# Bilinear feature interaction on one core: x replicated through DRAM by DMA in fp32, e spread into PSUM, six tables looked up by one-hot rows

**Trace summary.** The page is one execution under the profiler, slowest core; times in us unless marked ns, Lnnn a source line. Parts: engine busy times, 40 slices in busy tenths (PEclk is TensorE's granted clock), DMA queues, the critical chain, the costliest instruction groups (busy, mean ns, idle before and its releaser), DMA issues.

```text
span 303.3 us, 4779 instructions
## 1 busy us (share of the span) xinstructions
PE 253.6 (84%) x1829; PEld 146.7 (48%) x1829; DVE 164.3 (54%) x232; ACT 119.2 (39%) x173; POOL 204.2 (67%) x196
## 2 busy tenths in 40 slices
PE   0049999986989979983999599949996799989995
PEld 0015466532456646551566356524654366646564
DVE  3349669599389509820586048702980097408800
ACT  3404248430675354440653165324532335423022
POOL 4877668777777778777777777777777787720000
PEclk9999999998799999996799869996999589999999
DMA  6949951000300030002100030003000000000000
GB/s 194 211 151 247 188 167 53 6 7 8 92 5 9 9 93 4 9 7 49 50 7 7 9 90 6 7 7 93 4 7 7 7 4 7 9 3 0 0 2 1
DMA packets 12882, 13.89 MB, mean 46 GB/s; under 512 B 5956, under 2 KB 9684, under 8 KB 12616
## 3 DMA queue, kind: packets, MB, share of 16 engines
q1 hardware_dynamic: 6696, 12.15, 14.3%
q0 software_dynamic: 6144, 1.59, 5.7%
q10 hardware_dynamic: 32, 0.01, 0.0%
HBM read 13.71 MB, written 0.02 MB: 45 GB/s over the span
## 4 chain that ended last, share of the span: by engine, by line
POOL 57%; issue 18%; DMA 12%; PE 10%; SPq 1%; ACT 1%; POOLq 1%; DVE 0%; ACTq 0%
POOL e_nat L302 57%; DMA ids<-in_ids_dram 9%; PE sc L658 2%; PE sc L666 2%; PE zp L642 2%; SPq L266 1%; DMA idx<-idx_flat 1%; PE xr L617 1%; DMA e_nat<-in_tbl_dram,ids 1%; PE sc L674 1%; PE sc L605 1%; DMA idx_flat<-in_small_ids_dram 1%; PE sc L654 0%; POOLq L96 0%; PE xr L620 0%
## 5 line engine op out<-in xcount | busy, mean ns | idle before, releaser
L302 POOL DMA_INDIRECT e_nat<-in_tbl_dram,ids x192 | 204.0, 1062 | 63.8 <-issue 61.4
L541 DVE TENSOR_TENSOR prod<-xr,e_rep 128x512 f32<-128x512 f32 x160 | 98.2, 680 | 26.3 <-ACT e_rep L378 15.3
L466 DVE TENSOR_TENSOR x_rest<-x_in,x_parts 128x1248 f32<-128x1248 f32 x8 | 18.2, 2274 | 72.5 <-ACT x_parts L312 72.5
L384 ACT ACTIVATE x_t<-sc 117x1024 bf16<-117x1024 bf16 x32 | 32.7, 1023 | 52.5 <-PE sc L579 52.2
L716 PE MATMUL xr<-prod,small_parts 125*64 125x512 bf16 x136 | 27.1, 404 | 19.6 <-DVE prod L514 19.2
L617 PE MATMUL xr<-x_t,const_b 117*128 117x512 bf16 x128 | 40.1, 397 | 3.4 <-DVE prod L541 2.5
L642 PE MATMUL zp<-prod,c 128*32 128x256 f32 x640 | 39.4, 392 | 0.0
L658 PE MATMUL sc<-z,w 128*128 128x256 f32 x128 | 36.2, 405 | 0.0
L666 PE MATMUL sc<-h,w 128*128 128x256 f32 x128 | 31.3, 387 | 0.1
L514 DVE TENSOR_SCALAR prod<-idx,const 125x2048 bf16<-125x2048 f16 x34 | 23.8, 754 | 12.0 <-DMA idx<-idx 8.8
L642 PEld LDWEIGHTS zp<-prod,c 128*32 128x32 f32 x640 | 19.6, 112 | 14.8 <-issue 4.1
(11 more groups left out here) (70 smaller groups left out, 202.9 us busy)
## 6 DMA issues: line engine op xcount, KB each, us to landing
x_in<-in_r_x_dram SPq DMA_DIRECT2D x8, 624.0 KB, 4.8
e_nat<-in_tbl_dram,ids POOLq DMA_INDIRECT x192
idx<-idx SPq DMA_DIRECT2D x4, 500.0 KB
dense_w<-n_dense_and_weights_dram SPq DMA_DIRECT2D x1, 1536.0 KB, 22.6
sel_a<-in_sel_a_dram SPq DMA_DIRECT2D x1, 1280.0 KB, 17.1
w<-in_W_top_z_dram SPq DMA_DIRECT2D x1, 512.0 KB, 13.9
w<-in_W_top_dram SPq DMA_DIRECT2D x1, 512.0 KB, 21.1
small<-in_alpha_and_tables_dram SPq DMA_DIRECT2D x1, 312.0 KB, 3.2
```

The source lines that it names most:

```text
L302: nc.gpsimd.indirect_dma_start(e_nat[u][:, j, n * D:(n + 1) * D], None, T[f"tbl_{t}"], bass.IndirectOffsetOnAxis(ap=ids[u][:, j, t:t + 1], ...
L384: nc.scalar.activation(dst, src, ACT.Copy).then_inc(free, 1)
L541: nc.vector.tensor_tensor(prod[:, b, :].rearrange("p (a n) -> p a n", a=2), xr[k][:].rearrange("p (a n) -> p a n", a=2), e_rep[:, c:c + 1, ...
```

**Starting point.**

- measured, median of 3: 307.39 us
- profiled execution, span: 303.3 us
- TensorE (PE) busy: 253.6 us, 84%
- GpSimd (POOL) busy: 204.2 us, 67%
- VectorE (DVE) busy: 164.3 us, 54%
- ScalarE (ACT) busy: 119.2 us, 39%
- moved by DMA: 13.89 MB, mean 46 GB/s
- mean granted TensorE clock: 0.931 of full speed

**Computes.**

```python
# B = 2048 samples, 16 tables of width 16, x0 is (2048, 39, 16)
e = jnp.stack([tbl_0[ids[:, 0]], ..., tbl_15[ids[:, 15]]], axis=1)      # (2048, 16, 16)

def rec(xl, x0, w, alpha, hv):                                          # xl = e
    b, s, d = xl.shape                                                  # s = 16, d = 16
    f = x0.shape[1]                                                     # f = 39
    A = jnp.repeat(x0, s, axis=1)
    Bm = jnp.repeat(xl, f, axis=2).reshape(b, s * f, d)
    return jnp.einsum('bnh,bnd,nk,khd,kd->bkh', A, Bm, alpha, w, hv[..., 0])

z = rec(e, r_x0, L0_rec_w, L0_rec_alpha, L0_rec_hv).reshape(2048, -1)   # (2048, 256)
h = jnp.concatenate([z, dense_ctx], axis=1)                             # (2048, 272)
h = jnp.maximum(h @ W_top1 + b_top1, 0.0)                               # 512 wide
h = jnp.maximum(h @ W_top2 + b_top2, 0.0)                               # 256 wide
y = h @ W_top3                                                          # (2048, 1)
```

**Patch.**

- x is loaded as it lies, transposed on TensorE in fp32 (10 transposes a step instead of 32 in bf16 after a split), copied by ScalarE to SBUF, stored to a buffer in DRAM, and loaded from there with each row repeated to 8 partitions: per step 128 x 4096, 128 x 4096 and 128 x 2048 floats, 5.2 MB, double buffered. The split and the spreading matmuls of x are gone.
- e is spread into three PSUM banks and VectorE reads it there; it multiplies in place in 5 instructions a step of 128 x 2048 elements, where there were 20 of 128 x 512.
- Tables 4 and 5 join the tables looked up by one-hot rows: 54 chunks instead of 34. 10 tables are gathered, 160 gathers instead of 192. All of e has a buffer of its own, so no gather waits for a buffer.
- The dense context's term of the first layer is fp32, not split bf16; the last layer has its weights stationary; every engine's program is unrolled; the weights W_top1 and W_top2 are loaded only once the one-hot rows are used up, since they share their space. The 20 KB x 128 of x's odd buffers hold the one-hot indices and alpha's tables first.

```diff
-DENSE_PAIRS = [(0, 1), (9, 15)]
+DENSE_PAIRS = [(0, 1), (4, 5), (9, 15)]
-GATHERED = [14, 2, 3, 4, 5, 6, 7, 8, 10, 11, 12, 13]
+GATHERED = [7, 8, 10, 11, 12, 6, 13, 2, 3, 14]
...
+X_AFTER = {-1: 0, 6: 1, 24: 2, 44: 3}
+X_AHEAD = len(X_AFTER)
+ALPHA_AFTER = {28: 0, 29: 1, 30: 2, 31: 3, 32: 4}
+C_AFTER = {34: 0, 35: 1, 36: 2}
+LAYERS_FIRST = (6, 7)
...
+            def store_x_t(s):
+                k, before = scratch("xc", s)
+                sp.wait_ge(sc_free[k], before + 1)
+                dst = x_dram[s].rearrange("(b r) n -> r b n", r=P)
+                sp.dma_start(dst[:, 0:XT - 1], x_t[s % 2][:, 0:XT - 1]).then_inc(x_t_out[s % 2], 16)
+                for o in range(2):
+                    sp.dma_start(dst[64 * o:64 * o + 64, XT - 1], x_t[s % 2][o::2, XT - 1]).then_inc(x_t_out[s % 2], 16)
+
+            def load_x(c, s):
+                rows, cols = (16, H * W) if c < 2 else (16, HALF_H * W)
+                src = x_dram[s, 2 * P * c:2 * P * c + rows * cols // W].rearrange("(f o h) n -> f o (h n)", f=rows, o=1)
+                sp.dma_start(xp[c][s % 2][:], src.to_broadcast([rows, NW, cols])).then_inc(x_in[c][s % 2], 16)
...
+            store_x_t(0)
+            load_x_nat(2)
+            sp.wait_ge(x_t_out[0], X_OUT)
+            for c in range(3):
+                load_x(c, 0)
+            store_x_t(1)
+            load_x_nat(3)
+            sp.dma_start(dense[:], T["dense_and_weights"][0:DENSE_ROWS, 0:B + N1]).then_inc(mlp_in, 16)
+            store_x_t(2)
+            load_x_nat(4)
+
+            sp.wait_ge(c_mm, 3)
+            sp.wait_ge(x_t_out[1], X_OUT)
+            load_x(0, 1)
+            store_x_t(3)
+            load_x_nat(5)
+
+            last = NCH - 1
+            sp.wait_ge(oh_ready[last % NOH], last // NOH + 1)
             load_x(1, 1)
...
+            load_x(2, 1)
+            sp.wait_ge(oh_used[last % NOH], last // NOH + 1)
+            sp.dma_start(w1, T["W_top1_z"]).then_inc(mlp_in, 16)
+            sp.dma_start(w2, T["W_top2"].rearrange("(c p) n -> p c n", p=P)).then_inc(mlp_in, 16)
+            for s in range(2, STEPS):
+
+                sp.wait_ge(x_t_out[s % 2], X_OUT * (s // 2 + 1))
+                for c in range(3):
+                    sp.wait_ge(contracted, 5 * (s - 2) + min(2 * (c + 1), 5))
+                    load_x(c, s)
+                    if c == 1 and s + 2 < STEPS:
+                        store_x_t(s + 2)
+                        if s + 4 < STEPS:
+                            load_x_nat(s + 4)
...
-            with pool.Fori(0, STEPS // 2) as i:
-                for u in range(2):
-                    pool.wait_ge(ids_in[u], 16 * i + 16)
-                    pool.wait_ge(e_read[u], i + ONE)
-                    pool.sem_inc(turn, 1)
...
+            for g in range(STEPS * SUB):
+                if g == 0:
+                    pool.wait_ge(ids_in[0], 16)
+                if g == SUB:
+                    pool.wait_ge(ids_in[1], 16)
+                for n, t in enumerate(GATHERED):
+                    nc.gpsimd.indirect_dma_start(
+                        e_nat[:, g, n * D:(n + 1) * D], None, T[f"tbl_{t}"],
+                        bass.IndirectOffsetOnAxis(ap=ids[:, g, t:t + 1], axis=0)).then_inc(gathered[g // SUB], 16)
...
+            for s in range(STEPS):
+                for c in range(3):
+                    dve.wait_ge(x_in[c][s % 2], 16 * (s // 2 + 1))
+                    dve.wait_ge(e_full, 3 * s + c + 1)
+                    e = e_rep[c][:, 0:W].rearrange("p (o n) -> p o n", o=1).to_broadcast([P, HALF_H, W])
+                    for half in range(2 if c < 2 else 1):
+                        x = xp[c][s % 2][:, half * HALF_H * W:(half + 1) * HALF_H * W].rearrange("p (h n) -> p h n", n=W)
+                        nc.vector.tensor_tensor(x, x, e, ALU.mult).then_inc(prod_ready, 1)
...
+            for s in range(STEPS + 1):
+                if s == 1:
+                    pe.wait_ge(mlp_in, 48)
+                if s in LAYERS_FIRST or s == STEPS:
+                    first_layer(0, s - 1)
+                    first_layer(1, s - 1)
+                    second_layer(s - 1)
+                    third_layer(s - 1)
+                    if s == STEPS:
+                        break
+                transpose_e(s)
+                late_layers = 0 < s and s not in LAYERS_FIRST
+                if late_layers:
+                    first_layer(0, s - 1)
+                spread_e(s)
+                if late_layers:
+                    first_layer(1, s - 1)
+                contract(0, s)
+                contract(1, s)
+                if late_layers:
+                    second_layer(s - 1)
+                if s + X_AHEAD < STEPS:
+                    transpose_x(s + X_AHEAD)
+                contract(2, s)
+                contract(3, s)
+                if late_layers:
+                    third_layer(s - 1)
+                contract(4, s)
```

More of the change, by code:

```diff
@@ L28 @@
 F, H, K = 39, 16, 16
+FPAD = 40
 NW = 8
@@ L92, with uses_of @@
 V_END = V_W3 + N2 // P
+OH_ORDER = [(n, t, c) for n, pair in enumerate(DENSE_PAIRS) for c in range(max(CHUNKS[t] for t in pair)) for t in pair if c < CHUNKS[t]]
+LAST_OF_PAIR = [max(k for k, o in enumerate(OH_ORDER) if o[0] == n) for n in range(NPAIR)]
+X_AFTER = {-1: 0, 6: 1, 24: 2, 44: 3}
[3 more added lines that the diff above has]
+LAYERS_FIRST = (6, 7)
+XPARTS = ("xa", "xb", "xc")
+def uses_of(s):
+    rows = [("eT", s)] if s < STEPS else []
+    layers = [(name, s - 1) for name in ("a0", "a1", "b")] if s > 0 else []
+    x = [(name, s + X_AHEAD) for name in XPARTS] if s + X_AHEAD < STEPS else []
+    y = [("y", s - 1)] if s > 0 else []
+    return layers + y + rows + x if s in LAYERS_FIRST else rows + layers + x + y
+PRO_USES = [(name, s) for s in range(X_AHEAD) for name in XPARTS]
+USES = PRO_USES + [use for s in range(STEPS + 1) for use in uses_of(s)]
 def interaction_tower(nc, T, out):
@@ L168, in interaction_tower @@
[L168 to L175, removed]
+        x0_even = sb("x0_even", [P, H * W])
+        x1_even = sb("x1_even", [P, H * W])
+        x2_even = sb("x2_even", [P, HALF_H * W])
@@ new lines, in interaction_tower @@
+        idx_b = x2_odd[:].bitcast(F16).rearrange("p (t b) -> p t b", b=B)
+        idx = [idx_a[:, n, :] if n < 4 else idx_b[:, n - 4, :] for n in range(NDENSE)]
+        late = sb("late", [P, NOH * B // 2])
+        onehot = [late[:, n * B // 2:(n + 1) * B // 2].bitcast(BF16) for n in range(NOH)]
+        w1 = late[:, 0:2 * N1].rearrange("p (a n) -> p a n", a=2)
+        w2 = late[:, 2 * N1:4 * N1].rearrange("p (c n) -> p c n", c=N1 // P)
+        y = late[0:1, 4 * N1:4 * N1 + B]
+        bank = [ctx.enter_context(nc.psum_tensor(f"bank{k}", [P, 512], F32)) for k in range(8)]
@@ L182, in interaction_tower @@
         oh_ready = [sem(f"oh_ready{n}") for n in range(NOH)]
-        oh_read = [sem(f"oh_read{n}") for n in range(NOH)]
+        oh_used = [sem(f"oh_used{n}") for n in range(NOH)]
         oh_kept = sem("oh_kept")
[L185 to L190, removed]
@@ L198, in interaction_tower @@
-        mult = [sem(f"mult{k}") for k in range(NXR)]
-        contracted = [sem(f"contracted{a}") for a in range(2)]
+        et_ready = sem("et_ready")
+        e_full = sem("e_full")
+        prod_ready = sem("prod_ready")
+        contracted = sem("contracted")
         z_ready = sem("z_ready")
[L202 to L234, removed]
@@ L288, in _ @@
-            with sp.Fori(0, STEPS // 2 - 1) as i:
-                ahead(i, 0)
-                ahead(i, 1)
+            for n in range(NDENSE):
+                sp.dma_start(idx[n], idx_dram[n:n + 1, :].to_broadcast([P, B])).then_inc(idx_all[n], 16)
+                if n == 1:
+                    sp.dma_start(vectors[:], T["vectors"]).then_inc(vectors_in, 16)
+            sp.dma_start(x0_odd[:, 0:sel_a_f].bitcast(BF16), T["sel_a"]).then_inc(sel_a_in, 16)
+            sp.dma_start(sel_o_sb[:], T["const_b"][:, B_SO:B_SO + NOT * P]).then_inc(sel_o_in, 16)
@@ L326, in _, with keep @@
             nc.scalar.activation(small_parts[:, :, 1, :], small_rest[:], ACT.Copy).then_inc(small_mid, 1)
-            hi(0, 0)
-            mid(0)
+            def keep(n):
+                last = LAST_OF_PAIR[n]
+                act.wait_ge(oh_used[last % NOH], last // NOH + 1)
+                for g in range(4):
+                    nc.scalar.activation(oh_t[:, n, g * 512:(g + 1) * 512], bank[g][:], ACT.Copy).then_inc(oh_kept, 1)
             def copy_al():
@@ L430, in _, with empty_x @@
+            def empty_x(s):
+                for name in XPARTS:
+                    empty(name, s)
+            empty_x(0)
+            empty_x(1)
+            keep(0)
+            empty_x(2)
             copy_al()
-            hi(0, 1)
-            keep(0, range(4))
             copy_c()
-            mid(1)
-            act.wait_ge(dense_in, 16)
-            nc.scalar.activation(dense_parts[:], dense_w[:], ACT.Copy).then_inc(dense_cast, 1)
-            act.wait_ge(oh_kept, 4)
```

(159 more changed lines are left out.)

469 lines of the change are left out of this document (108 added, 361 removed).

**After the run.** Run time went down by 4.7%.

The changed kernel takes 297.56 us (median of 6 runs, 291.11 to 308.85) against 307.54 us before (median of 6, 303.18 to 309.25). Its runs fall into a faster and a slower group, and over the fast runs alone (291.1, 291.8 and 292.1 us) the ratio to before is 0.953, 95% interval 0.944 to 0.962. So the kernel is faster, by 4.7% in that ratio and by 3.2% in the medians of all runs, and not by the 14% that 263 us would have been. The profile shown is of the longest execution, 308.85 us, so its clock rows show the costly case; a second profile of the same kernel, of 299.23 us, comes with the last experiment.

The account below looks back on a forecast made before the run. Gathers on GpSimd were taken as the bound, with TensorE's steps and DMA rising towards it: about 225 us for 160 gathers plus a 34 us tail gave 259 us, a few added for waits made 263 us, range 250 to 290.

Parts of the forecast that it names:

- the forecast had 18: End of the kernel: the last contraction, z, three layers and the output take some 18 us.
- The gathers bound the end: GpSimd's gathers to the end: 160 at 1.38 us, about 225 us with start and landing, then the tail, 259 us.
- a tail of 34 us: After the last gather: e's transpose and spread with five products, 12 us, then last contraction to output, some 18 us.
- About 60 MB at 250 GB/s: DMA over all steps: grows from 13.9 MB to about 60 MB, 21 to 26 us a step at 250 GB/s.
- The last x near 244 us, for an end at 262 us: DMA at the end: the last x arrives near 244 us, so the kernel ends at 262 us.
- Eight steps of about 20 us of TensorE: After the prologue ends near 70 us: eight TensorE steps of about 20 us reach step 7 at about 225 us.
- The strongest way to the other side: Slow transfers or delayed gathers bring the last x or e near 300 us, end 320 us; slower by over 2%: 0.08.

Follow-up runs that it names:

- the last experiment: Idle matmuls for TensorE ahead of each contraction in steps 4 to 7, against the changed kernel on the same chip: 296.41 us, 297.64 us without.

**Why the prediction was wrong.**

The forecast was 263 us for a kernel that takes 297.6 (before: 307.5). It had the direction right and the size wrong: a fall of 44 us was forecast, and the medians differ by 10.0 us, the lowest times by 12.1.

**Main cause.** The kernel needs 55 us after its last x has landed, where the forecast had 18. Two things hold it up, and neither alone explains the time. Its 61 MB keep the DMA engines full until about 250 us, so that x comes late: step 5 has its x only at 213 us. From there TensorE runs layers and products strictly in turn, because the program puts a step's layers ahead of the next step's own work in the last two steps. The last x has landed by 252 us, and the profiled execution ends at 307. With the layers mixed among the products in every step, and nothing else changed, the kernel took 280.6 us (17.0 less). With 12.6 MB of x left unloaded, and nothing else changed, it took 278.8 us (18.8 less). With both, and the weights on another queue, it took 252.4 us (45.1 less).

Point by point:

- *The gathers bound the end: 160 at 1.38 us each, the last landing at 225 us, and a tail of 34 us, so 259 us.* The gathers' own times were right (the last one issued at 208.9 us, at 1.29 us each, a little faster than forecast). In the changed kernel they are off the path: step 7 used rows in its transpose at 271 us whose gather had been issued 62 us before. No run shows them binding. The kernel with the layers mixed, less x and the weights on another queue ended 38 us after its last gather, near the forecast tail, but there TensorE was busy for 110 of 111 us and did not wait for a gather.
- *About 60 MB at 250 GB/s, so step 1 waits until about 100 us and the last x arrives near 244 us.* This was right. 61.02 MB moved, stretches of 30 us ran at 235 to 247 GB/s, step 1 waited until 102.6 us, and the last x had landed by 252 us, 8 us later than forecast.
- *The last x near 244 us, for an end at 262 us*: **this is the step that failed.** It gave 18 us to what follows the last x, as if the last step had its e spread and its other products done by then, and only the end of one step and one round of layers were left. The trace has 55 us there: layers of step 6 (20 us), the transpose, spread and products of step 7 (14 us), and layers of step 7 with the output (22 us). The 18 us were a fair price for the last piece: in the kernel with all three edits 18 us pass from the last product to the end. The order was in the diff: in steps 6 and 7 the three layers stand before the transpose of e. With inputs there and TensorE late, that order puts a whole round of layers in front of the products.
- *Eight steps of about 20 us of TensorE.* Right where layers are mixed in: steps 1 to 4 start 20 us apart. Wrong for the last two, which start 43 and 34 us after the step before. The forecast had no term for TensorE's clock, and it is the smaller part: one group of four first-layer matmuls (line L526) takes 2.01 us in them and 1.06 us in the mixed steps, the two clock levels of 1.2 and 2.4 GHz, and a round of layers takes 19 to 20 us where it takes 13 at the full clock. Ahead of the slow rounds TensorE was partly idle, waiting for VectorE's products or for x (8.5 busy of 13 us); but in a second profile of the same kernel one round kept the full clock behind the same 8.5 of 13 us, so that share alone does not decide it. The Trainium skill, TensorE: Matmul & The Clock Gate, section "What's actually happening", says that the default state is throttled and activity releases it; by that rule TensorE should keep the full clock if it is given work in its waits, and with idle matmuls put into them the clock was 0.95 to 1.00 in all three rounds of layers, where the first profile had 0.64 to 0.69. The kernel gained only 1 us from it (296.4 against 297.6), as the idle work delayed the end of step 5 by about 5 us, and one of the three rounds of the kernel without it ran at 1.00 anyway; so the clock's share is shown in the length of a round, about 6 us each, not in the total. At the full clock step 7 still started 27.7 us after step 6 with the layers first, against 18.4 us with them mixed and less x.
- *The strongest way to the other side: transfers at 200 GB/s, or the gathers' small packets held up.* Neither decided it. Transfers ran at 235 to 247 GB/s. Gathers did land late, 11.6 us after their issue in the median, but GpSimd went on issuing at 1.29 us each, and no step waited for one at the end. The Trainium skill, DMA: Bandwidth & Descriptors, section "Queues, rings and completion order", says that each DMA engine takes turns between queues packet by packet, which fits such a delay behind large x transfers; no run here isolated it.
- *The wait for the weights* (17 us of TensorE at step 1) looks like an easy gain and is none by itself: with their loads on another queue step 1 started 22.8 us earlier, step 5 started its last product 3.0 us earlier, and the time was 299.0 us against 297.6. While the DMA engines are full, the earlier start turned into longer waits for x (67.6 us instead of 22.7). With 12.6 MB of x left out, the kernel that also had the weights on the other queue started step 5 12.2 us earlier than the one without (180.9 against 193.1 us).

That lead is a likely reason why all three edits gain 9 us more than the sum of the two that gained alone (45.1 against 35.8); no run has the mixed layers and less x without the weights' queue, so this is not shown. Also open is why the loads of x run at 240 GB/s, and what made the clock stay up in one round and fall in the others.

**What to carry to other kernels.**

When a change takes away the bound, work out the end again from the new last arrival by walking the program order of the engine behind it: everything that the order puts between that arrival and the end is in the tail, also work of earlier steps that could have been done before. A gain ahead of a stretch in which a shared resource is full can come back as a wait, as 22.8 us of lead did here; with fewer bytes in that stretch, more of the lead was kept. And an engine order written for one bound (layers first, because a gather will be late) should be checked against the bound that the kernel really has.

**What the runs showed of the hardware that was not expected.**

- The DMA rate differed at the same share of busy engines. Windows of the changed kernel: the first holds the one-hot indices, repeated to 128 partitions, and part of a plain load of 1.3 MB; the second mostly x, repeated to 8 partitions, beside its stores and the gathers.

```profile
15.00:23.00 8.00, 7.41 (x40) 5.13 (x42) 7.63 (x12) 0.59 (x2) 6.12 (x6) 1.00 1.03 408
...
130.00:160.00 30.00, 29.73 (x218) 19.58 (x219) 19.83 (x9) 6.98 (x17) 22.65 (x24) 1.00 1.04 240
```

  That is 408 against 240 GB/s at shares of 1.03 and 1.04. As an estimate from these two rows, 61 MB at 408 GB/s are 150 us, and x would not have come late. The cause was not tried.
- Some DMA instructions took long to issue. SyncE's loads of x took 0.6 us each in the median, but up to 8.4 us (line L231), and one store took 7.7 us, all while the DMA engines were full. The last x of step 5 was issued behind such a store.
- Gathers landed later while x was loaded: 11.6 us from issue to landing in the median of the changed kernel (7.3 to 16.3), and 5.6 us (3.5 to 12.2) in the kernel with the layers mixed, the weights on another queue and 12.6 MB of x less. They were issued at 1.29 us each in both.
- The same program ran from 289.1 to 308.9 us in ten executions. The two profiles of it had three and two of their last three rounds of layers at 0.64 to 0.69 of the clock, and such a round is some 6 us longer.
